# Graph layer with three hops: the query product per unit from SBUF states, with the queries in PSUM

**Trace summary.** How to read it: one execution, slowest core, us unless ns; L and a number is a source line. 1 busy time by engine, 2 the same in 40 slices (tenths; PEclk the granted TensorE clock), 3 DMA queues, 4 the chain that set the end, 5 groups by cost and what they waited for, 6 DMA issues and landing times. The chain is left out here.

```text
span 1664.4 us, 22235 instructions
## 1 busy us (share of the span) xinstructions
PE 1282.9 (77%) x5842; PEld 797.2 (48%) x5842; DVE 1411.9 (85%) x2657; ACT 1091.3 (66%) x2992; POOL 1191.9 (72%) x1185
## 2 busy tenths in 40 slices
PE   4888888889888477778827777785778889888673
PEld 3666666566666344455513233332333335555452
DVE  6888988899998479999989999994656678999994
ACT  4998998699999555555535555545777766555552
POOL 7777777777775177777637777766766776777776
PEclk8999999899999789988868999987999899888997
DMA  4455554476666379999957888884433465666660
GB/s 135 101 129 116 128 128 123 119 173 163 161 152 147 95 221 333 324 334 320 331 192 281 317 301 309 305 304 114 114 114 108 116 181 160 177 178 176 173 173 16
DMA packets 282083, 313.84 MB, mean 189 GB/s; under 512 B 169105, under 2 KB 198665, under 8 KB 269670
## 3 DMA queue, kind: packets, MB, share of 16 engines
q1 hardware_dynamic: 225030, 246.39, 48.0%
q0 software_dynamic: 56928, 66.04, 15.7%
HBM read 214.54 MB, written 161.32 MB: 226 GB/s over the span
## 5 line engine op out<-in xcount | busy, mean ns | idle before, releaser
L608 POOL DMA_INDIRECT state<-state_hop,slot_of_src x392 | 392.0, 1000 | 135.4 <-issue 112.6
L870 PE MATMUL bank<-product,ident 128*128 128x512 f32 (+1 forms) x800 | 383.8, 638 | 128.0 <-DVE product L1237 127.8
L795 ACT ACTIVATE bank<-state,norm 128x512 f32<-128x512 f32 x392 | 254.6, 681 | 163.8 <-DMA state<-state_hop,slot_of_src 131.0
L1237 DVE TENSOR_TENSOR product<-bank,queries 128x512 f32<-128x512 f32 x392 | 263.0, 691 | 104.5 <-ACT bank L795 99.7
L870 PEld LDWEIGHTS bank<-product,ident 128*128 128x128 f32 x800 | 161.2, 206 | 344.1 <-issue 186.5
L584 POOL DMA_INDIRECT row_of_src<-node_rows,pos_int x196 | 195.3, 996 | 103.6 <-issue 58.2
L570 POOL DMA_INDIRECT x_edges<-in_x,dst_tiles x196 | 205.9, 1051 | 59.9 <-issue 58.8
L570 POOL DMA_INDIRECT x_edges<-in_x,src_tiles x196 | 199.9, 1020 | 62.6 <-issue 56.7
L624 POOL DMA_INDIRECT out<-rows,dst_out x196 | 192.4, 982 | 67.8 <-issue 53.3
L1443 DVE SCALAR_TENSOR_TENSOR acc<-acc,same_as_before,bank 128x512 f32<-128x512 f32 x196 | 146.5, 748 | 10.9 <-ACT bank L795 10.3
L1231 DVE SCALAR_TENSOR_TENSOR acc<-acc,same_as_before,bank 128x512 f32<-128x512 f32 x196 | 148.0, 755 | 0.0
(11 more groups left out here) (224 smaller groups left out, 2858.3 us busy)
## 6 DMA issues: line engine op xcount, KB each, us to landing
state_hop<-acc SPq DMA_DIRECT2D x96, 1024.0 KB, 4.7
x_nodes<-in_x SPq DMA_DIRECT2D x49, 256.0 KB, 4.6
src_row<-in_src_row SPq DMA_DIRECT2D x49, 256.0 KB, 3.6
out<-out_rows SPq DMA_DIRECT2D x49, 256.0 KB
dst_row<-in_dst_row SPq DMA_DIRECT2D x49, 256.0 KB, 3.5
kv_rows<-kv SPq DMA_DIRECT2D x49, 256.0 KB
gg<-head_sums SPq DMA_DIRECT2D x98, 128.0 KB
kv_back<-kv_rows SPq DMA_DIRECT2D x49, 256.0 KB
```

What stands on the lines that cost most here:

```text
L608: pool.indirect_dma_start(out=mg[u % 4][:, k, :], out_offset=None, in_=d_m[hop - 1], in_offset=bass.IndirectOffsetOnAxis(ap=sidx[:, t:t + ...
L795: act.activation(pw[t % len(pw)][:, :], mg[u % 4][:, k, :], ACT.Copy, scale=wn12[:, t:t + 1]).then_inc(weighted, 1)
L870: ins = ten.matmul(ph[:, 0:k * D].rearrange("p (c j) -> p c j", j=HD), ident[:, :], part, start=(r == 0), stop=(r == HD - 1))
L1237: vec.tensor_tensor(ihj(pr[u // 2 % 2][:, u % 2 * EH + t % EH, :]), ihj(pw[t % len(pw)][:, :]), over_j(Q[:, t, :]), ALU.mult).then_inc(mul ...
```

**Old kernel.**

| | us |
|---|---|
| median of three runs (lowest, highest) | 1666.32 (1665.83, 1671.27) |
| profiled execution, its own time | 1666.23 |
| its span in the trace | 1664.4 |

**Reference program.**

```python
HEADS, D, KHOPS = 8, 8, 3
norm = deg_inv[row] * deg_inv[col] * edge_weight
hidden = V * hopwise[0]
for hop in range(KHOPS):
    if hop == 0:
        Kj = relu(K[row] + ef)
        msg = norm * einsum('ehi,ehj->ehij', Kj, V[row])
        M = segment_sum(msg, col, num_segments=n)
        ...
    else:
        M = segment_sum(norm * M[row], col, num_segments=n)
        ...
    H = einsum('nhi,nhij->nhj', Q, M)
    nrm = sqrt(sum((H / sqrt(D)) ** 2, axis=-1))
    H = H / maximum(1, nrm)[..., None]
    hidden = hidden + hopwise[hop + 1] * H
return x + hidden.reshape(n, HEADS * D)
```

**Change tried.** In hop 1 ScalarE copies the queries of a unit into a PSUM bank, still scales the gathered tiles into PSUM, now three banks instead of five, and VectorE chains them; one product per unit is then taken from the chained states in `acch`. In hop 2 ScalarE scales the queries, not the states, and VectorE takes one product per unit from the gathered states. A state buffer is given back in hop 2 by the product instead of by ScalarE. Since hop 1's head sums come from chained states, the output stage chains only hops 0 and 2; their places in `gg` are exchanged.

```diff
+HOP_OF = (0, 2, 1)
...
-        pwd, phd = bank[0:5], bank[5:7]
-        pwx, phx, pxx = bank[4:6], (bank[6], bank[3]), bank[7]
+        pwd, pqd, phd = bank[0:3], bank[3:5], bank[5:7]
+        pqx, phx, pxx = bank[4:6], (bank[6], bank[3]), bank[7]
...
-                    wait(pool, weighted, (hop - 1) * T + EH * (u - 4 + 1))
+                    if hop == 1:
+                        wait(pool, weighted, EH * (u - 4 + 1))
+                    elif u >= 4:
+                        pool.wait_ge(multiplied, CU + u - 4 + 1)
...
-                    if 0 <= u < CU:
-                        pw = pwd if hop == 1 else pwx
-                        if hop == 2 and u == 0:
-                            act.wait_ge(g_done, GROUPS)
+                    if hop == 1 and 0 <= u < CU:
+                        wait(act, multiplied, u - 1)
+                        act.activation(pqd[u % 2][:, 0:W], flat(Q[:, u * EH:(u + 1) * EH, :]), ACT.Copy)
                         for k in range(EH):
                             t = u * EH + k
                             act.wait_ge(tile_in[t % RG], state_no(hop, t))
-                            wait(act, multiplied, (hop - 1) * T + t - len(pw) + 1)
-                            act.activation(pw[t % len(pw)][:, :], mg[u % 4][:, k, :], ACT.Copy,
+                            wait(act, acc_h, t - len(pwd) + 1)
+                            act.activation(pwd[t % len(pwd)][:, :], mg[u % 4][:, k, :], ACT.Copy,
                                            scale=wn12[:, t:t + 1]).then_inc(weighted, 1)
...
+                    if hop == 2 and 0 <= u + 1 < CU:
+                        v = u + 1
+                        act.wait_ge(multiplied, CU + max(v - 1, 0))
+                        if v == 1:
+                            act.wait_ge(g_done, GROUPS)
+                        for k in range(EH):
+                            t = v * EH + k
+                            ins = act.activation(pqx[v % 2][:, k * D:(k + 1) * D], Q[:, t, :], ACT.Copy,
+                                                 scale=wn12[:, t:t + 1])
+                        ins.then_inc(weighted, 1)
...
-            def by_query(hop, t):
-
-                u, pw = t // EH, pwd if hop == 1 else pwx
-                vec.tensor_tensor(ihj(pr[u // 2 % 2][:, u % 2 * EH + t % EH, :]), ihj(pw[t % len(pw)][:, :]),
-                                  over_j(Q[:, t, :]), ALU.mult).then_inc(multiplied, 1)
+            def by_query(u, states, queries):
+
+                out = pr[u // 2 % 2][:, u % 2 * EH:(u % 2 + 1) * EH, :]
+                vec.tensor_tensor(out.rearrange("p k (h i j) -> p (k h) i j", h=HEADS, i=HD),
+                                  states.rearrange("p k (h i j) -> p (k h) i j", h=HEADS, i=HD),
+                                  queries.rearrange("p (c i) -> p c i", i=HD).unsqueeze(3).to_broadcast(
+                                      [P, EH * HEADS, HD, HD]), ALU.mult).then_inc(multiplied, 1)
...
-                        for k in range(EH):
-                            t = u * EH + k
-                            c = (hop - 1) * T + t
-                            vec.wait_ge(weighted, c + 1)
-                            if hop == 1:
+                            for k in range(EH):
+                                t = u * EH + k
                                 before = acch[u % 3][:, k - 1, :] if k else acch[(u - 1) % 3][:, EH - 1, :]
+                                vec.wait_ge(weighted, t + 1)
                                 wait(vec, acc_h, t)
                                 vec.scalar_tensor_tensor(acch[u % 3][:, k, :], before, same[:, t:t + 1],
-                                                         pw[t % len(pw)][:, :], ALU.mult, ALU.add).then_inc(acc_h, 1)
-                            if hop == 2 or u < LAST or k < EH - 2:
-                                by_query(hop, t)
-                        if hop == 1 and u == LAST:
-                            for k in range(EH - 2, EH):
-                                by_query(hop, u * EH + k)
+                                                         pwd[t % len(pwd)][:, :], ALU.mult, ALU.add).then_inc(acc_h, 1)
+                            vec.wait_ge(acc_h, EH * (u + 1))
+                            by_query(u, acch[u % 3][:, :, :], pqd[u % 2][:, 0:W])
+                        else:
+                            for k in range(EH):
+                                t = u * EH + k
+                                vec.wait_ge(tile_in[t % RG], state_no(hop, t))
+                            vec.wait_ge(weighted, T + u + 1)
+                            by_query(u, mg[u % 4][:, :, :], pqx[u % 2][:, 0:W])
...
-                        before = gg[u % RB][:, :, k - 1, :] if k else gg[(u - 1) % RB][:, :, EH - 1, :]
+                        before = gg[u % RB][:, 0:2, k - 1, :] if k else gg[(u - 1) % RB][:, 0:2, EH - 1, :]
                         wait(vec, chained, t)
-                        vec.scalar_tensor_tensor(gg[u % RB][:, :, k, :], before, same[:, t:t + 1], gg[u % RB][:, :, k, :],
+                        vec.scalar_tensor_tensor(gg[u % RB][:, 0:2, k, :], before, same[:, t:t + 1], gg[u % RB][:, 0:2, k, :],
                                                  ALU.mult, ALU.add).then_inc(chained, 1)
```

More of the change, by code:

```diff
@@ L432, in load_back @@
                 wait(sync, chained, EH * (u - RB + 1) + 1)
-                sync.dma_start(gg[u % RB][:, 1, :, :], by_slot(d_g[1])[:, c, :]).then_inc(back_in[u % RB], 16)
+                sync.dma_start(gg[u % RB][:, 2, :, :], by_slot(d_g[1])[:, c, :]).then_inc(back_in[u % RB], 16)
                 wait(sync, g0_set, u - RB + 1)
@@ L439, in load_back @@
                 sync.wait_ge(g_kept[m % 2], 16 * len(range(m % 2, GROUPS, 2)) + landed(m, m % 2, 2))
-                sync.dma_start(gg[u % RB][:, 2, :, :], by_slot(d_g[2])[:, c, :]).then_inc(back_in[u % RB], 16)
+                sync.dma_start(gg[u % RB][:, 1, :, :], by_slot(d_g[2])[:, c, :]).then_inc(back_in[u % RB], 16)
                 wait(sync, added, u - RB + 1)
@@ L827, in _ @@
                         t = u * EH + k
-                        ins = act.activation(gm[u % 2][:, k, :], gg[u % RB][:, HOPS - 1, k, :], ACT.Copy,
+                        ins = act.activation(gm[u % 2][:, k, :], gg[u % RB][:, 1, k, :], ACT.Copy,
                                              scale=at_x[:, t:t + 1])
@@ L988, in _ @@
                     if m == DE:
-                        ten.wait_ge(multiplied, T)
+                        ten.wait_ge(acc_h, T)
                     turn_dense(ptd, zd[m % 2], turned1_d)
@@ L1044, in _ @@
                         i, k = (hop - 1) * GROUPS + m, group_of(m)
-                        ten.wait_ge(multiplied, (hop - 1) * T + 2 * EH * m + k)
+                        ten.wait_ge(multiplied, (hop - 1) * CU + min(2 * m + 2, CU))
                         wait(ten, g_done, i - 1 if hop == 1 or m else i)
                         if hop == 2 and m == 0:
-                            ten.wait_ge(multiplied, T)
+                            ten.wait_ge(acc_h, T)
                         for r in range(HD // 2 if hop == 1 and m == GROUPS - 2 else HD):
@@ L1093, in _ @@
             ten.wait_ge(base_set, 1)
-            ten.matmul(pxo[:, 0:D], carry[:, :], gg[(CU - 1) % RB][:, HOPS - 1, EH - 1, :], start=True, stop=True).then_inc(x_pe, 1)
+            ten.matmul(pxo[:, 0:D], carry[:, :], gg[(CU - 1) % RB][:, 1, EH - 1, :], start=True, stop=True).then_inc(x_pe, 1)
         @block.vector
@@ L1167, in prep_out @@
                     c = slice(k * EH * HEADS, (k + 1) * EH * HEADS)
-                    own.add(vec.tensor_copy(fac[:, c], hopf[:, k + 1:k + 2].to_broadcast([P, EH * HEADS])))
+                    own.add(vec.tensor_copy(fac[:, c], hopf[:, HOP_OF[k] + 1:HOP_OF[k] + 2].to_broadcast([P, EH * HEADS])))
                     own.add(vec.tensor_copy(xfac[:, k * HEADS:(k + 1) * HEADS],
```

**After the run.** Run time went up by 1.3%.

The changed kernel takes 1690.22 us (1688.09 to 1692.09, four runs) against 1668.09 us before in the same comparison: a ratio of 1.0131, interval 1.0106 to 1.0156. It is 22 us slower; 1656 us were forecast.

The account below looks back on a forecast made before the run. GpSimd's stream of indirect DMAs was taken to bound both hops and the output, with VectorE close behind in hop 1. The terms gave 1666.3 + 2 - 8 - 5 = 1655.3 us; predicted 1656 us, range 1641 to 1673.

Parts of the forecast that it names:

- the forecast's three terms: Changes to the kernel's time by stage: hop 1 plus 2 us, hop 2 minus 8, output minus 5.
- Hop 1 was to lose 2 us: Hop 1: VectorE's 5.25 us per unit, slightly above GpSimd's 5.2, ends the hop 0 to 5 us later, said 2.
- that spacing: Hop 1 on VectorE: four chained sums next to each other take 4 x 0.76 = 3.05 us per unit.
- the wide product: Hop 1 on VectorE: one product of four times the size takes 0.60 + 3 x 0.53 = 2.2 us.
- the way to end slower: Dependent sums or wide product run longer: at 5.6 us per unit hop 1 grows by 20 us; slower 0.15.
- was to gain 8 us: Hop 2: with ScalarE lighter, about 8 us of GpSimd's waiting for state buffers goes.
- kept a part of it back: Hop 2: not all of the 22.8 us beyond plain issue goes, as buffers come free only after the whole product.
- The output stage was to gain 5 us: Output stage: 5 us gained of 14.5 at most, as the start of the stage keeps its waits.
- 0.25 was forecast: Output stage: a chain operation of 128 instead of 192 columns saves 0.06 us, 0.25 us of VectorE time per unit.
- the sentence that the scatters then take over as the limit: Output stage: VectorE is 97% busy, but after its 12 us saving the scatters become the limit.
- 14.5 us was to be had: Output stage: scatters idled 67.8 us, 53.3 of it issue, so 14.5 us is the most to be had.
- whose waits the forecast kept: Start of the output stage: its waits stay, so the gain is put at 5 us.

**Why the prediction was wrong.**

The change made the kernel 22 us slower, 1690.22 us against 1668.09, where 1656 was forecast. Two of the forecast's three terms missed, hop 1 and the output.

Hop 1 was to lose 2 us and lost 18.8. There VectorE now takes four chained sums in a row and then one product over the whole unit of four tiles, where sums and products alternated before. The forecast put the four dependent sums at four times 0.76 us, about their own length. The step that failed is that spacing: inside a run of sums each starts 0.85 us after the one before, and the four take 3.33 us, not 3.05. With 2.21 us for the wide product, which the forecast had right, a unit takes 5.54 us instead of 5.25, 0.33 above the 5.2 us in which GpSimd gathers one; over 49 units that is 16 us. With the products of the unit before put between the sums, and the banks, the queries in PSUM and the states in SBUF kept, a sum and a product took 1.25 us again, hop 1 fell from 289.0 to 274.2 us and the kernel to 1675.23 us. That is the main cause of the loss: the products no longer stand between the sums, where they had covered the dependence. The spacing was taken from two sums of 192 columns with SBUF inputs; the trace before had the right one, the only two neighbouring sums of hop 1 at its end, 1.59 us for two of 0.75, so 0.84 us apart:

```profile
1117.83 1.59 DVE L1443 SCALAR_TENSOR_TENSOR acc<-acc,same_as_before,bank 128x512 f32<-128x512 f32 x2
```

The prediction did name this as the way to end slower, at 5.6 us per unit and 20 us for the hop.

Hop 2, where ScalarE now scales 64 query columns per tile instead of 512 state columns, was to gain 8 us and gained 9.3. With hop 2's part alone the kernel took 1659.31 us, 0.9926 of the time before (interval 0.9902 to 0.9949), its hop 2 257.3 us. The mechanism was right: buffers return earlier, and GpSimd's waits for them went from 13.8 us in 16 gaps to 0.3 in one; each gap still holds the 0.30 us that any issue takes, so 13.8 - 16 x 0.3 = 9 us is what they were worth. The forecast kept a part of it back because a buffer now comes free only after the whole product; that cost nothing.

The output stage was to gain 5 us, by a chain of two hops instead of three, and lost 11.7. VectorE's step per unit did shrink, by 0.30 us from 5.10 to 4.80, where 0.25 was forecast. The step that failed is the sentence that the scatters then take over as the limit, at a rate that the sum left as it was. They were the limit already. In the trace before, GpSimd's waits in this stage, other than plain issue, were these (us in total, times, longest):

```profile
POOL out L624 <- ACT rows L835: 10.8, 9, 5.5
POOL out L624 <- DMA out<-rows,dst_out: 3.7, 12, 0.3
```

Two of them, 3.21 and 5.46 us, stand at the stage's start; the other 19 are as long as an issue, 0.3 us. So not 14.5 us was to be had but 14.5 - 21 x 0.3 = 8.2, all at the start, whose waits the forecast kept. They shrank by 1.7 us. The scatters' rate did not stay: their mean went from 982 to 1050 ns, 13.4 us over 196, because 23 of them took some 1.5 us and 24 more some 1.07; 13.4 - 1.7 is the 11.7 us lost. With the chain over three hops put back (one execution, of a kernel that chains hop 1 twice and so does not compute the layer), the output took 257.5 us and a scatter 981 ns. With the narrow chain and a useless operation that made the step 5.18 us, the output took 263.7 us, the kernel 1681.85. With the step at 4.80 us but one input of the 768-column multiplication in PSUM, the output took 261.9 us, the kernel 1680.72, with 4 scatters over 1.2 us instead of 23; the 28 that started inside a multiplication so changed took 0.97 or 0.98 us. So the shorter step is what brought scatters and multiplication together, and the multiplication's two SBUF inputs are what held the scatters. The Trainium skill, SBUF — State Buffer, section "SBUF: two separate sides", describes an exclusive port pair that VectorE and GpSimd share, taken also by a VectorE operation with two SBUF inputs while GpSimd reads SBUF; the fall from 23 long scatters to 4 agrees with it.

The terms add up: 1.2 us up to the first gather, 18.8 - 9.3 + 11.7 for the three stages, 22.4 us of 22.5 between the spans. What stays open is when exactly a scatter is held and for how long. In the kernel before, 20 of the 21 scatters that started within 0.03 us of the multiplication's start took 0.97 us, and in the changed kernel the 23 that started 0.26 to 0.31 us into it took some 1.53. Of those 23, 22 ended not with the multiplication but some 0.2 us after the two chained sums behind it.

**What to carry to other kernels.**

Dependent operations placed next to each other can cost more than their lengths say, here 0.85 us for each of 0.75; look in the trace for two neighbours of the same shape, and keep independent work between them if it has to be done anyway. When a faster engine falls out of step with another one, check the other's operation times again before using its old rate as the limit: here 0.3 us less VectorE work per step cost 12 us. Idle time is no reserve until the part that every issue takes is subtracted: of the 14.5 us that the scatters seemed to wait, 8.2 were waits. Parts of a change that act in separate stages are worth timing separately, as hop 2's part alone was 0.7% faster than the kernel before.

**What the hardware showed that was not expected.**

A product of 512 columns starts 0.65 us after a sum that it does not depend on, while the sum still runs; a sum starts 0.85 us after the sum that it depends on, 0.10 us beyond that one's end. A product of 2048 columns takes 2286 ns with an input in PSUM; the Trainium skill, VectorE: DVE Perf Modes, section "The TRN2 errata — SBUF-src ops pay a fixed extra latency per instruction", gives 2291 ns for a float32 tensor_tensor of that size, and the trace agrees.

A scatter that started 0.26 us into a 768-column VectorE multiplication took some 1.53 us with both of the multiplication's inputs in SBUF; with one of them in PSUM, scatters that started 0.12 to 0.93 us into it took 0.97 or 0.98 us. Turning a one-input clamp of 96 columns into a two-input one raised the long scatters from 23 to 42, to some 1.97 us each, and the time by 24 us; the step changed with it, to 4.85 us, so how much the second input made of that is not shown.
